# Windowed attention and feed-forward stack: scores in four blocks of two head pairs with both parities in turn, one signal for both masks, and a new order of work on all engines

### What does this kernel compute?

```python
def attn_layer(x, Wqkv, qs, ksc, Wo):
    q, k, v = jnp.split(x @ Wqkv, 3, -1)          # then split into 16 heads of 64
    q = l2norm(q) * qs
    k = l2norm(k) * ksc
    q = q * cos * scale + rotate_half(q) * sin * scale
    k = k * cos * inv + rotate_half(k) * sin * inv
    out = local_attention(q, k, v)
    return out @ Wo

def local_attention(q, k, v):                      # windows of w = 32, keys of the window before and its own
    sim = jnp.einsum('bhwie,bhwje->bhwij', bq, bk2) * QK_SCALE
    sim = jnp.where(mask, -jnp.finfo(sim.dtype).max, sim)
    attn = jax.nn.softmax(sim, -1)
    return jnp.einsum('bhwij,bhwje->bhwie', attn, bv2)

for i in range(DEPTH):
    x = attn_layer(shift_tokens(x), ...) + x
    x = ffn_layer(shift_tokens(x), ...) + x        # layer norm, x @ W1 + b1, a * gelu(gate) @ W2 + b2
```

### What was edited?

`scores` no longer takes one parity and half of its pairs. It takes a quarter, two head pairs, and for each pair first the four windows of parity 0, then the four of parity 1. Its first block waits until both output buffers of the tile before have been read (before, each parity waited for its own). `pe_s` rises once for a tile, after the last block, and both masks, `carry` and `store_qk` wait for that. The number of instructions and their sizes are the same. The orders of all four compute engines are written anew: below are TensorE's in full and VectorE's new one (its old one is in the kernel above). ScalarE's and GpSimd's lists hold the same stages as before in another order, with two table loads per step as before.

```diff
@@ -493,21 +493,21 @@
                         last = pe.transpose(tr[c % 2][:, i * P:(i + 1) * P], qkn[:, c, i * P:(i + 1) * P], ident[:, :])
                     last.then_inc(pe_tqk, 1)
 
-                def scores(T, par, half):
+                def scores(T, quarter):
                     p = T % 2
-                    if half == 0:
-                        pe.wait_ge(dve_o, tile_done(T - 1, par, 2))
-                        if par == 0:
-                            pe.wait_ge(act_k, tile_done(T, 3, 4))
-                            pe.wait_ge(pool_carry, tile_done(T))
-                    for pair in range(4 * half, 4 * half + 4):
-                        for w in range(WPT):
-                            r = slice(par * DH, (par + 1) * DH)
-                            last = pe.matmul(sv[par][w * WIN:(w + 1) * WIN, pair * KEYS:(pair + 1) * KEYS],
-                                             qT[r, p, pair, w * WIN:(w + 1) * WIN],
-                                             kT[r, p, pair, w * WIN:w * WIN + KEYS],
-                                             start=True, stop=True, skip_group_check=True)
-                    if half == 1:
+                    if quarter == 0:
+                        pe.wait_ge(dve_o, tile_done(T - 1, 1, 2))
+                        pe.wait_ge(act_k, tile_done(T, 3, 4))
+                        pe.wait_ge(pool_carry, tile_done(T))
+                    for pair in range(2 * quarter, 2 * quarter + 2):
+                        for par in range(2):
+                            for w in range(WPT):
+                                r = slice(par * DH, (par + 1) * DH)
+                                last = pe.matmul(sv[par][w * WIN:(w + 1) * WIN, pair * KEYS:(pair + 1) * KEYS],
+                                                 qT[r, p, pair, w * WIN:(w + 1) * WIN],
+                                                 kT[r, p, pair, w * WIN:w * WIN + KEYS],
+                                                 start=True, stop=True, skip_group_check=True)
+                    if quarter == 3:
                         last.then_inc(pe_s, 1)
 
                 def turn_prob(T, par):
@@ -591,108 +591,106 @@
                 for t in STEPS:
                     if n == TILES[0]:
                         if in_stack(t):
-                            project(t, 2)
+                            project(t, 0)
+                        if in_stack(t - 3):
+                            out_product(t - 3)
+                        if in_stack(t - 2):
+                            turn_prob(t - 2, 0)
+                        if in_stack(t):
+                            project(t, 1)
+                        if in_stack(t - 3):
+                            f_centre(t - 3)
+                        if in_stack(t - 2):
+                            turn_prob(t - 2, 1)
+                            outputs(t - 2, 0, 0)
                         if in_stack(t - 1):
                             turn_qk(t - 1, 0)
                         if in_stack(t - 3):
-                            f_rep(t - 3)
+                            f_var(t - 3)
+                        if in_stack(t):
+                            project(t, 2)
                         if in_stack(t - 1):
                             turn_qk(t - 1, 1)
                         if in_stack(t - 2):
+                            outputs(t - 2, 0, 1)
                             outputs(t - 2, 1, 0)
+                        if in_stack(t - 3):
+                            f_rep(t - 3)
                         if in_stack(t):
                             project(t, 3)
                         if in_stack(t - 2):
                             outputs(t - 2, 1, 1)
+                        if in_stack(t - 1):
+                            turn_qk(t - 1, 2)
+                            turn_qk(t - 1, 3)
                         if in_stack(t - 3):
                             f_hidden(t - 3)
                         if in_stack(t - 1):
-                            turn_qk(t - 1, 2)
+                            scores(t - 1, 0)
+                        if in_stack(t - 2):
+                            turn_out(t - 2, 0)
+                            turn_out(t - 2, 1)
                         if in_stack(t):
                             values(t, 0)
                         if in_stack(t - 1):
-                            turn_qk(t - 1, 3)
+                            scores(t - 1, 1)
                         if in_stack(t - 3):
                             f_w2(t - 3)
-                        if in_stack(t - 2):
-                            turn_out(t - 2, 0)
-                        if in_stack(t - 1):
-                            scores(t - 1, 0, 0)
-                            scores(t - 1, 0, 1)
+                        if in_stack(t - 1):
+                            scores(t - 1, 2)
+                            scores(t - 1, 3)
                         if in_stack(t):
                             values(t, 1)
-                        if in_stack(t - 1):
-                            scores(t - 1, 1, 0)
-                        if in_stack(t - 2):
-                            turn_out(t - 2, 1)
-                        if in_stack(t - 1):
-                            scores(t - 1, 1, 1)
-                        if in_stack(t + 1):
-                            project(t + 1, 0)
-                        if in_stack(t - 2):
-                            out_product(t - 2)
-                        if in_stack(t - 1):
-                            turn_prob(t - 1, 0)
-                        if in_stack(t + 1):
-                            project(t + 1, 1)
-                        if in_stack(t - 2):
-                            f_centre(t - 2)
-                        if in_stack(t - 1):
-                            turn_prob(t - 1, 1)
-                            outputs(t - 1, 0, 0)
-                        if in_stack(t - 2):
-                            f_var(t - 2)
-                        if in_stack(t - 1):
-                            outputs(t - 1, 0, 1)
                     else:
                         if in_stack(t + 1):
-                            turn_qk(t + 1, 0)
-                            values(t + 1, 0)
-                        if in_stack(t):
-                            outputs(t, 0, 1)
-                        if in_stack(t - 1):
-                            f_w2(t - 1)
-                        if in_stack(t + 1):
-                            values(t + 1, 1)
                             turn_qk(t + 1, 1)
                         if in_stack(t):
                             outputs(t, 1, 0)
+                            outputs(t, 1, 1)
+                        if in_stack(t + 2):
+                            project(t + 2, 0)
+                            project(t + 2, 1)
                         if in_stack(t + 1):
                             turn_qk(t + 1, 2)
-                        if in_stack(t):
-                            outputs(t, 1, 1)
-                        if in_stack(t + 2):
-                            project(t + 2, 0)
-                        if in_stack(t + 1):
                             turn_qk(t + 1, 3)
-                        if in_stack(t + 2):
-                            project(t + 2, 1)
                         if in_stack(t):
                             turn_out(t, 0)
+                        if in_stack(t + 1):
+                            scores(t + 1, 0)
+                        if in_stack(t):
                             turn_out(t, 1)
                         if in_stack(t + 1):
-                            scores(t + 1, 0, 0)
-                            scores(t + 1, 0, 1)
+                            scores(t + 1, 1)
+                            scores(t + 1, 2)
+                            scores(t + 1, 3)
                         if in_stack(t):
                             out_product(t)
-                        if in_stack(t + 1):
-                            scores(t + 1, 1, 0)
-                            scores(t + 1, 1, 1)
                         if in_stack(t + 2):
                             project(t + 2, 2)
+                        if in_stack(t):
+                            f_centre(t)
+                        if in_stack(t + 2):
                             project(t + 2, 3)
                         if in_stack(t):
-                            f_centre(t)
+                            f_var(t)
                         if in_stack(t + 1):
                             turn_prob(t + 1, 0)
                         if in_stack(t):
-                            f_var(t)
                             f_rep(t)
                         if in_stack(t + 1):
                             turn_prob(t + 1, 1)
                             outputs(t + 1, 0, 0)
                         if in_stack(t):
                             f_hidden(t)
+                        if in_stack(t + 2):
+                            values(t + 2, 0)
+                            values(t + 2, 1)
+                        if in_stack(t):
```

(148 more changed lines are left out.)

162 lines of the change are left out of this document (20 added, 142 removed).

### What does the profiler show before the change?

One profiled execution on the slowest core, in us unless ns is written; L12 is line 12 of the kernel. 1 busy time (PEld: TensorE's weight loads), 2 busy tenths in 40 slices (PEclk: granted clock), 3 DMA queues, 4 the chain that ended last, 5 costly groups with the idle time before them and its releaser, 6 DMA issues. The chain is left out here.

```text
span 901.9 us, 36757 instructions; the slowest of 8 cores (897.1 to 901.9 us)
## 1 busy us (share of the span) xinstructions
PE 787.3 (87%) x14774; PEld 574.3 (64%) x14774; DVE 681.2 (76%) x1216; ACT 641.1 (71%) x1317; POOL 666.3 (74%) x1022
## 2 busy tenths in 40 slices
PE   2689999999999999999847945899989998999884
PEld 1257777777777777777633313667766776777663
DVE  2589999999999999997436035778887888878852
ACT  2458888888888888887535824677778767876772
POOL 2789999999999999998140017887888788888840
PEclk9989999999999999999867968999999999999997
DMA  8643534534535435223007001123524335243210
GB/s 231 179 143 104 147 92 144 147 99 137 147 102 144 137 97 147 80 52 94 3 1 235 1 0 47 50 73 99 159 77 120 92 89 154 73 125 79 61 50 10
DMA packets 56025, 90.69 MB, mean 101 GB/s; under 512 B 10032, under 2 KB 17200, under 8 KB 55856
## 3 DMA queue, kind: packets, MB, share of 16 engines
q1 hardware_dynamic: 55856, 88.34, 34.5%
HBM read 34.63 MB, written 9.63 MB: 49 GB/s over the span
## 5 line engine op out<-in xcount | busy, mean ns | idle before, releaser
L1046 POOL TENSOR_TENSOR rot<-t 128x512 f32<-128x512 f32 x168 | 212.8, 1272 | 35.4 <-DVE t L894 35.2
L1085 POOL TENSOR_TENSOR qkn<-rot,rn 128x512 f32<-128x512 f32 x168 | 173.9, 1048 | 3.4
L893 DVE TENSOR_TENSOR t<-duo,table 128x512 f32<-128x512 f32 x168 | 115.2, 685 | 25.4 <-ACT sq L701 22.5
L701 ACT ACTIVATE sq<-duo 128x512 f32<-128x512 f32 x168 | 100.2, 597 | 36.7 <-PE duo L461 36.7
L459 PE MATMUL duo<-w_pair,in_hi 128*128 128x512 f16 x252 | 100.3, 398 | 17.2 <-POOL in_lo L1075 11.4
L894 DVE TENSOR_TENSOR t<-duo,table 128x512 f32<-128x512 f32 x168 | 114.2, 680 | 0.0
L493 PE MATMUL duo<-ident,qkn 128*128 128x128 f32 x672 | 102.1, 277 | 8.9 <-POOL qkn L1085 8.9
L900 DVE TENSOR_REDUCE n<-sq 128x16 f32<-128x1024 f32 x84 | 102.0, 1214 | 4.2 <-ACT sq L701 2.6
L506 PE MATMUL sv_all<-kT,qT 64*32 64x64 f32 x5376 | 97.1, 218 | 3.8 <-issue 3.7
L461 PE MATMUL duo<-w_pair,in_lo 128*128 128x512 f16 x252 | 99.0, 393 | 0.0
L460 PE MATMUL duo<-w_pair,in_hi 128*128 128x512 f16 x252 | 99.0, 393 | 0.0
(11 more groups left out here) (128 smaller groups left out, 1626.7 us busy)
## 6 DMA issues: line engine op xcount, KB each, us to landing
arena<-arena SPq DMA_DIRECT2D x252, 128.0 KB, 2.5
arena<-arena SPq DMA_DIRECT2D x168, 64.0 KB, 2.1
w_stage<-in_wqkv SPq DMA_DIRECT2D x36, 256.0 KB, 4.7
w_split<-w_pair SPq DMA_DIRECT2D x36, 256.0 KB, 2.8
w_pair<-w_split SPq DMA_DIRECT2D x36, 256.0 KB, 3.9
lw<-in_layer_w SPq DMA_DIRECT2D x24, 256.0 KB, 3.5
lw<-in_layer_w SPq DMA_DIRECT2D x24, 170.5 KB, 3.9
lw<-in_layer_w SPq DMA_DIRECT2D x12, 192.0 KB, 4.3
```

The source lines that it names most:

```text
L701: act.activation(sq[:, c, :], proj[c % 2][:, :], ACT.Square).then_inc(act_sq, 1)
L893: dve.tensor_tensor(t1[:, b, :].rearrange("p (h d) -> p h d", d=DH), src, cos, ALU.mult)
L1046: pool.tensor_tensor(rot[:, c, :], t1[:, c % 2, :], t2[:, c % 2, :], ALU.add).then_inc(pool_add, 1)
L1085: pool.tensor_tensor(qkn[:, c, :].rearrange("p (h d) -> p h d", d=DH), rot[:, c, :].rearrange("p (h d) -> p h d", d=DH), rn[:, c, :].unsqu ...
```

### What were the times without the change?

| what | value |
|---|---|
| device time, median of 3 | 906.1 us (905.68 to 936.03) |
| the profiled execution: its time, its span on the slowest core | 903.64 us, 901.9 us |
| PE, DVE, ACT, POOL busy, share of the span | 87%, 76%, 71%, 74% |
| 60 to 420 us (first stack): PE, DVE, ACT, POOL busy | 356.39, 335.78, 303.46, 334.78 us of 360 |
| 640 to 660 us (second stack): PE, DVE, ACT, POOL busy | 18.34, 16.46, 15.53, 16.94 us of 20 |
| one mask add (L907), row maximum (L913) | 688 ns, 686 ns |
| one subtraction (L1092), exponential (L733) | 1043 ns, 630 ns |
| granted TensorE clock, mean of each core | 0.957 to 0.965 |

### What was expected?

The prediction took TensorE to bound the first stack, and in the second mostly TensorE plus its wait for rstd. It summed 906 - 21 (scores) + 5 (later masks) - 4 (rstd wait) = 886 us, 8 in 10 between 868 and 906.

### What happened to the run time?

Change in run time: -0.33%.

The changed kernel takes 903.1 us (median of 21 runs) against 906.7 us of the kernel before in the same sessions: a ratio of 0.9967, 95% interval 0.9951 to 0.9983. It is faster by 0.33%, where 2.2% was forecast. The profiled executions have spans of 900.7 us now and 901.9 us before.

A forecast was written before the change was run, and what follows sets the result against it.

The forecast's parts named there:

- the scores become as fast as the outputs: Scores on TensorE with both parities in turn: from 16.1 ns each to near the outputs' 12.2 ns, 0.5 us per tile.
- this becomes 21 us: Both stacks: the faster scores' 0.5 us per tile saves 21 us over 42 tiles.
- if TensorE stays the limit: Condition on the 21 us saved by faster scores: TensorE must still bound the kernel after the change.
- little room: First stack: VectorE and GpSimd, 93% busy, were said to leave only little room for the faster scores' gain.
- +5: First stack: masks starting only after the last block bring back about 0.2 us of wait per step, costing 5 us.
- -4: Second stack: a transposition between f_var and f_rep fills half the 1.1 us rstd wait; up to 9 us, counted 4.
- The strongest way to the other side: Late signal and output-buffer wait cost TensorE 1 us per step, 42 against 25 us gains: 923 us; over 2% slower 0.08.

### Why was the prediction wrong?

**That the scores become as fast as the outputs was right.** The forecast was 12.2 ns instead of 16.1 ns each, 0.5 us per tile. In the changed kernel 32 scores took 0.39 us from their start to the successor's, 12.2 ns each, and the group's busy time fell from 97.1 to 74.7 us. Per tile of the first stack it was even 0.64 us: the forecast had read the rate from a block of 64, and the two blocks of 32 that stood apart had taken 0.58 us each before, 18.2 ns a score. The Trainium skill, page "TensorEngine Tiling (Array Packing)", section "Available Configurations", counts eight tiles of 64 rows by 32 columns in the array; the scores of one parity can use four of them, and with both in turn all eight. The trace agrees with the direction, at 16.1 against 12.2 ns, not with a factor of two.

**That this becomes 21 us was the step that failed, by its condition "if TensorE stays the limit".** In the first stack TensorE was full before (0.13 us idle in a step of 16.8 us). After the change its scores take 0.64 us less and it idles 0.74 us, and the step is still 16.8 us. The prediction had seen VectorE and GpSimd at 93% and called it little room, but put only 0.2 us of wait per step into its sum, 5 us in all, because it took 3.5 us for the chain from the last score to the transposition, beside 3.3 us of TensorE's work. The work was 3.3 us, but the time was 4.2 us. Ahead of the transposition alone TensorE waited 13.8 us in 21 steps, 0.66 us each. In the terms of the sum: the faster scores gave 13 us instead of 21, and the new orders with their one signal cost 10 us instead of the 1 us that is left of +5 and -4.

**The main cause of the small gain is that two opposite effects nearly cancel: the new orders with their one late signal cost about what the faster scores give.** With the new orders and the signal but the scores back in the old sequence the kernel took 1.0115 of the time before, so the orders cost 10 us by themselves (6 to 15 us by the interval); putting both parities in turn on top of that brought it to 0.9967, 13 us less. By stack, with stalls of single cores left out: the orders took the first from 380.5 to 388.2 us and the scores brought it back to 381.1; in the second it was 307.4, 309.4 and 304.9 us. The orders were needed all the same: the faster scores with their one signal in the old orders took 1.0919, as TensorE then waited 1.5 us per step in the first stack and 3.7 us in the second.

**Where the first stack's wait comes from: a chain through the three other engines that starts with the feed-forward's last product.** In the changed kernel 4.97 us (median) pass from the end of that product to the next transposition of probabilities, and TensorE's own instructions fill only 4.05 us of them. For 0.28 us it waits for the input of the next layer, which comes from that product through VectorE (residual), ScalarE (high half) and GpSimd (low half). For 0.63 us it waits for the exponential, since GpSimd's queue has the low half, a normalisation and then the subtraction. Before the change the same stretch was 6.77 us long with a wait of 0.06 us: the old order had more of TensorE's work there to cover the chain.

Three runs bear this out. With the scores in the old sequence again, 0.63 us slower per tile, the stretch took 4.96 us, although 0.24 us of the slower scores lie in it; the wait for the input shrank by as much, and the step grew by the other 0.40 us, the price of the two blocks ahead of the feed-forward's last product. With 0.5 us less for GpSimd to do elsewhere the stretch took 4.97 us and the time did not fall (0.9984 of the time before, with overlapping intervals); GpSimd then waited 0.49 us in a step for the input. Without the wait for the feed-forward's result the stretch and the step fell, but by 0.11 us only, since ScalarE's own queue brought the high half almost as late. So a step is 11.79 us of TensorE's work from the transposition to the feed-forward's last product, plus 4.97 us for the chain.

The one late signal is not what TensorE waits for in this stack. The first mask waited for the last score in 23 of 148 steps only, and the subtraction began 0.81 us (median) after the maximum was there, because the normalisation was ahead of it. With the subtractions moved ahead of the normalisation TensorE's wait for the exponential was gone (13.8 to 1.1 us). The steps in which no weights are split then fell to about 16.5 us, but those with a split, three in four, grew to 17.3 to 17.5 us, as TensorE waited for normalised q and k in them. Why only those is open; that a shorter subtraction would free all steps is not shown either, as that run hit another effect, below.

**In the second stack the mechanism was partly right, and its gain was given back twice.** The forecast counted 4 us from putting a transposition between two small products of the layer norm (f_var and f_rep), and 9 us from the scores. The wait for the layer norm's rstd, which stands between the two, fell from 17.2 to 3.0 us, better than forecast, and an undisturbed step went from 18.3 to 17.8 us, about 8 us in 17 steps. But TensorE waits for the exponential there too (7.2 us in 17 times), and here the late signal does count: the first mask waited for the last score in all of 112 steps, and the subtraction followed the maximum within 0.2 us. And some steps are stretched by stalls of 0.3 to 2.5 us that have no releaser: 5.2 us per core, and none before. Only 1.6 us (mean over the cores) to 2.5 us (stalls of single cores left out) were left of the stack.

**The stalls come with instruction loads.** In the longest, TensorE stood from 682.6 us to 685.16 us in the midst of 96 scores in a row. The DMA view of 682.6 to 683.7 us on that core has this:

```profile
q1 hardware_dynamic: 92, 0.15, 59.3%
q8 instruction: 1, 0.02, 5.4%
```

A packet of 16 KB of instructions is under way beside 92 data packets. In the second stack of the changed kernel 36 of the 45 such stalls over 0.25 us end 2.2 to 3.2 us after the start of one, a condition that any moment of that stack meets with a chance of only 0.2. The Trainium skill, page "Runtime: NRT & Kernel Launch", section "Instruction fetch mechanics", says that instructions are fetched in blocks of 16 KiB and that the cost is mostly hidden; the trace agrees on the size (118 packets of 1.93 MB together in the page), and with the cost for the kernel before, which has as many packets and no such stall, but hardly for the changed one. Two runs change the stalls. With the scores in the old, slower sequence in the new orders they fell to 2.6 us per core, so the rate of the scores has a part in them. With the weight loads of that stack cut to a fraction they fell to 3.8 us and the stack by 2 us, just outside the scatter of the runs that leave the stack alone (4.4 to 6.2 us), so the data traffic may have a part too. How the one leads to the other no run shows.

**The strongest way to the other side** was a softmax chain behind one late signal that makes TensorE wait 1 us per step. It named the place of the wait rightly, at 0.66 us in the first stack. Its reason fits the second stack; in the first the chain stood behind the next layer's input in GpSimd's queue and not behind the signal.

### What carries over to other kernels?

When the limiting engine is to get less work, look at what its next free time would wait for. In a new order, find each result that goes out through other engines and comes back to the limiting one, and count how much of that engine's own work stands between: here 4.05 us stood beside a chain of 4.97 us, where the old order had 6.7 us, so 0.6 us of work taken away became 0.6 us of wait. A signal that is merged or moved later has a price of its own, to be measured apart from the gain that it allows: run the new order with the old operation, and the old order with the new one.

### What did the runs show of the hardware?

VectorE and GpSimd took turns. VectorE's scalar_tensor_tensor on two SBUF operands (f32 and f16 in, f16 out, 128x512) took 0.69 us alone, GpSimd's 128x512 tensor_tensor 1.04 us. Where they met, over all cores of the changed kernel and of the one with the shorter subtractions, the one that began first kept its time, and the other took longer and ended after it: VectorE's 1.53 us (216 cases, 0.55 us after GpSimd's end), GpSimd's 1.48 to 1.49 us (133 cases, 0.90 us after VectorE's end). The Trainium skill, page "SBUF — State Buffer", section "Who interferes with whom", says that a VectorE instruction with two SBUF inputs contends with a GpSimd instruction that reads SBUF; the trace agrees. Less work on GpSimd thus made the kernel about 1% slower, by moving when the two meet.

Small products in two halves of the rows in turn run at 12.2 ns each, against 16.1 ns in a block of 64 and 18.2 ns in a block of 32 with one half alone. It is the same for four of one half and then four of the other as for one and one: the outputs change halves with every product, the scores after four.
